# Two-layer attention block on 8 cores: reordered tail of the nonlocal layer (inverse sums, last exponents, one load of x)

### Which function is being tuned?

```
x: (4, 256, 64, 64) fp32; L = 4096 tokens per image, C = 256 channels

# layer 0
s     = groupnorm(x) * gate                      # gate: one factor per channel
theta, phi, g = theta_w @ s + b, phi_w @ s + b, g_w @ s + b      # 128 x 4096 each
attn  = softmax(theta^T phi, axis=-1)            # 4096 x 4096
x1    = x + s + out_w @ (g @ attn^T) + out_b

# layer 1: linear attention with 8 heads of 32, on groupnorm(x1)
q, k, v = w_qkv @ gn(x1);  q = softmax(q over head dim) * scale;  k = softmax(k over tokens)
y     = w_out @ ((k v^T)^T q) + b_out
out   = x1 + layernorm_c(y) * g
```

### What was edited?

The last row's four exponents (cells 124 to 127), and their flips, stood at steps 128, 130, 132 and 134 and now stand at 128, 130, 131 and 132. The inverse of unit 14 goes from step 131 to 130 and that of unit 15 from 139 to 137, each with its copy on ScalarE one step later; the last unit's sums go from steps 136 and 137 to 133 and 134. The residual part of block 6 on ScalarE goes from step 134 to 133, that of the last block from 138 to 139. The load of x for block 6 is issued behind the send of cell 124 instead of behind that of cell 120.

```diff
-    LAST_AFFINE_AT, LAST_SUMS_AT = 138, 136
+    LAST_AFFINE_AT, LAST_SUMS_AT = 139, 133
...
-    NL_LAST_AT, AFFINE_LAST_AT = 129, 134
+    NL_LAST_AT, AFFINE_LAST_AT = 129, 133
+    EXPS_LAST_AT = (128, 130, 131, 132)
+    INV_LAST_AT = (130, 137)
...
     def behind(self, s, lag):
-        last = CELLS - ROW_CELLS
-        if s - lag < last:
-            return [s - lag] if s >= lag else []
-        c, odd = divmod(s - lag - last, 2)
-        return [last + c] if not odd and c < ROW_CELLS else []
+        return [s - lag] if lag <= s < CELLS - ROW_CELLS + lag else []
+
+    def last_row(self, s):
+        return [CELLS - ROW_CELLS + c for c in range(ROW_CELLS) if self.EXPS_LAST_AT[c] == s]
 
     def flips(self, s):
-        early = [n for n in self.behind(s, self.FLIP_LAG) if n < CELLS - ROW_CELLS]
-        return early + [n for n in self.behind(s, self.EXP_LAG) if n >= CELLS - ROW_CELLS]
+        return self.behind(s, self.FLIP_LAG) + self.last_row(s)
...
     def inverses(self, s):
-        return [u for u in range(UNITS) if s == (self.INV_AT + u * UNIT_CELLS if u else self.INV_FIRST_AT)]
+        steps = [self.INV_AT + u * UNIT_CELLS for u in range(UNITS - 2)] + list(self.INV_LAST_AT)
+        steps[0] = self.INV_FIRST_AT
+        return [u for u in range(UNITS) if s == steps[u]]
...
             b, at = divmod(n - self.FETCH_AT, BLOCK)
-            if at == 0 and 0 <= b < self.KEPT:
+            if at == 0 and 0 <= b < self.KEPT - 1:
                 fetch_x(b + 1)
+            if n == CELLS - ROW_CELLS:
+                fetch_x(self.KEPT)
...
-            for n in self.behind(s, self.EXP_LAG):
+            for n in self.behind(s, self.EXP_LAG) + self.last_row(s):
                 exp(n)
```

### What did one profiled run look like?

The page is one execution under the profiler, slowest core; times in us unless marked ns, Lnnn a source line. Parts: engine busy times, 40 slices in busy tenths (PEclk is TensorE's granted clock), DMA queues, the critical chain, the costliest instruction groups (busy, mean ns, idle before and its releaser), DMA issues. The chain is left out here.

```text
span 564.4 us, 9212 instructions; the slowest of 8 cores (561.1 to 564.4 us)
## 1 busy us (share of the span) xinstructions
PE 525.6 (93%) x3222; PEld 467.0 (83%) x3222; DVE 466.0 (83%) x737; ACT 391.3 (69%) x600; POOL 343.5 (61%) x193
## 2 busy tenths in 40 slices
PE   0699999999999999999999999999997899999893
PEld 0577888999999999989999999998997789887872
DVE  3755889989889889879988988987987789888567
ACT  3434688878968877888886787788786735454453
POOL 5450018788978888979897888898880233333010
PEclk9999999999999999999999999999998999999998
DMA  8300788788888879888878887987986824422203
GB/s 214 121 1 1 225 242 191 209 226 201 198 213 227 216 166 254 218 189 243 214 194 210 205 233 175 240 218 193 245 214 165 249 93 76 76 38 38 39 19 130
DMA packets 114894, 96.18 MB, mean 170 GB/s; under 512 B 38304, under 2 KB 106144, under 8 KB 114848
## 3 DMA queue, kind: packets, MB, share of 16 engines
q1 hardware_dynamic: 114848, 95.60, 66.2%
HBM read 16.39 MB, written 8.39 MB: 44 GB/s over the span
## 5 line engine op out<-in xcount | busy, mean ns | idle before, releaser
L425 POOL TENSOR_TENSOR pT<-pT,ph 128x1024 fp32r<-128x1024 f32 x92 | 221.0, 2410 | 86.3 <-ACT ph L683 86.2
L869 DVE TENSOR_SCALAR_CACHE_REDUCE cells<-psA 128x1024 f32<-128x1024 f32 x128 | 154.3, 1205 | 35.7 <-PE psA L443 31.1
L879 DVE STREAM_TRANSPOSE cells<-cells 128x1024 f32<-128x1024 f32 x128 | 158.2, 1236 | 3.6 <-ACT cells L630 3.6
L683 ACT ACTIVATE ph<-pT 128x1024 fp32r<-128x1024 f32 x104 | 110.1, 1059 | 57.2 <-PE psO L530 43.7
L630 ACT ACTIVATE cells<-cells,nm 128x1024 f32<-128x1024 f32 x128 | 145.7, 1138 | 2.7 <-DVE nm L874 2.5
L528 PE MATMUL psO<-ph,gT_h 128*128 128x256 f32 x512 | 128.9, 284 | 0.3 <-ACT ph L683 0.3
L530 PE MATMUL psO<-ph,gT_l 128*128 128x256 f32 x512 | 128.3, 283 | 0.0
L439 PE MATMUL psA<-phi_h,th 128*128 128x512 f32 x256 | 103.2, 403 | 1.4 <-DVE phi_l L836 0.9
L528 PEld LDWEIGHTS psO<-ph,gT_h 128*128 128x128 f32 x512 | 97.9, 191 | 5.1 <-ACT ph L683 0.5
L530 PEld LDWEIGHTS psO<-ph,gT_l 128*128 128x128 f32 x512 | 97.7, 191 | 4.6
L443 PE MATMUL psA<-phi_l,th 128*128 128x512 f32 x256 | 100.5, 393 | 0.0
(11 more groups left out here) (194 smaller groups left out, 760.0 us busy)
## 6 DMA issues: line engine op xcount, KB each, us to landing
pT<-cells SPq DMA_DIRECT2D x512, 128.0 KB, 2.7
cells<-in_x SPq DMA_DIRECT2D x7, 512.0 KB, 10.6
xr<-in_x SPq DMA_DIRECT2D x7, 512.0 KB, 4.8
l_kT<-l_ke SPq DMA_DIRECT2D x28, 128.0 KB, 3.2
th_d<-th_out SPq DMA_DIRECT2D x6, 512.0 KB, 4.5
th<-th_d SPq DMA_DIRECT2D x6, 512.0 KB, 4.8
x_d<-xr SPq DMA_DIRECT2D x6, 512.0 KB, 3.8
l_xs<-x_d SPq DMA_DIRECT2D x6, 512.0 KB, 10.4
```

The source lines that it names most:

```text
L425: ins = pool.tensor_tensor(p, p.bitcast(F32), high.bitcast(F32), ALU.subtract)
L683: ins = act.activation(self.ph[:, m % 2, :, :].rearrange("p k (a q) -> p a k q", q=QB), self.turned(u, at).bitcast(F32), ACT.Copy)
L869: ts_(self.cell(n), self.score_tile(n), 1.0, None, ALU.mult, ALU.max, accum_out=self.mx[:, r % 2, c:c + 1]).then_inc(self.evaced, 1)
L879: dve.transpose(self.cell(n), self.cell(n)).then_inc(self.flipped, 1)
```

### How fast was the old version?

| | |
|---|---|
| median time of 3 runs | 568.6 us (568.13 to 576.52) |
| time of the profiled execution, its span on the slowest core | 566.1 us, 564.4 us |
| spans of the 8 cores | 561.1 to 564.4 us |
| busy share of the span: PE, DVE, ACT, POOL | 93%, 83%, 69%, 61% |
| DMA: share of 16 engines' span in the transfers' queue | 66.2% |
| one `prob_high` (ACT, 128x1024), one exponent (ACT), one flip (DVE) | 1059, 1138, 1236 ns |
| send of a cell: four transfers of 128 KB each, median issue to landing | 2.7 us |
| load of `xr`: 512 KB, median issue to landing | 4.8 us |

### Did it help?

Change in run time: -0.74%.

The changed kernel took 563.71 us (median of 6 runs, 563.07 to 565.37), the kernel before 568.37 us beside it: ratio 0.9926, 95% interval 0.9908 to 0.9944, so 4.2 us less (3.2 to 5.2). The profiled execution took 563.35 us; its cores span 559.0 to 561.6 us.

A forecast was written before the change was run, and what follows sets the result against it. The prediction took layer 0's drain as bound by TensorE's list, which stands still twice; removing the waits gives 3.3 + 2.0 = 5.3 us less, so 563.3 us, range 560.0 to 567.0.

The forecast's parts named there:

- the term for the first wait: Layer 0's drain, ahead of block 6's projection: inverse copy ahead of the waiting probability copy, with the load moved, gains 3.3 us.
- the gain from the moved load: Sync queue, layer 0's drain: load of x behind cell 124's sends lets that cell land about 0.6 us earlier.
- the plain shift of layer 1: Layer 1, after the drain: should keep its length and shift as a whole.
- TensorE's second wait: Layer 0's drain at 447.16, 2.29 us for unit 15's copy: most goes, about 2 us.
- The nearer exponents: End of layer 0: the last cell's earlier exponent and earlier sends may add one us to the gain.
- The slower outcome: Load of x lands after 438 us, ScalarE stands before it, later probability copies wait: gains gone, about 570 us.

### Why was the prediction right in the time and wrong in several of its steps?

The forecast was 563.3 us (560.0 to 567.0); 563.71 us was measured, 4.2 us less than before by the ratio 0.9926. The main cause of the gain is that TensorE no longer stands still for the copies of the last two units' inverses, and that its clock, which had fallen to half on some cores behind those waits, no longer falls there. Call the drain the time from the last copy-out of scores to the multiplication of the last unit by its inverse, on the mean of eight cores. With both inverses moved alone it went from 32.73 to 28.36 us, as short as in the whole change (28.29 to 28.85 us in two profiled executions), and no core fell to half clock in it, against five of eight before. In time, unit 14's inverse moved alone gave 0.0038 of it (ratio 0.9962), and putting unit 15's back in the changed kernel lost 0.0048 (0.9962 against 0.9914 beside it): together the 0.0086 of the whole. But the shorter drain pays in full only with the last row's exponents nearer as well: with both inverses moved and the exponents at their old steps the ratio was 0.9977 (0.9948 to 1.0006), with the exponents alone put back in the changed kernel 0.9980 (0.9948 to 1.0013). Moved alone, the exponents gave nothing (1.0001) and the drain was 34.02 us.

The steps that failed are the size of the term for the first wait, the gain from the moved load within it, and the plain shift of layer 1; the clock stood in no term. Point by point:

- **TensorE's first wait** (3.50 us ahead of the projection of block 6, for unit 14's copy behind a waiting probability copy): the mechanism was right, and the wait is gone. Its term, 3.3 us together with the moved load, was too large. Unit 14's inverse moved alone brought 2.2 us of time and 1.5 us of drain, of which 0.9 us on cores that kept full clock (30.41 us on three cores, against 31.35 on three before); put back in the changed kernel it cost 1.1 us of drain. The projection did start 3.1 us earlier, but TensorE then waited 1.5 us on the mean for cell 124's copy, and for unit 15's inverse as before. The term was also read on the core where the product behind the projection came latest, and whose clock had just fallen: it started 16.69 us behind the last copy-out there, 15.64 us on the mean of the cores. From the start of the projection to that product took 2.38 us there (432.33 to 434.71), and 1.48 us at full clock on another core of the same execution (430.12 to 431.60). The start forecast for it (431.4, so 13.4 us behind the last copy-out) came true, with 13.46 us on the mean of the changed kernel.
- **The load of x moved behind the sends**, counted at 0.6 us within that term: this step failed. With the load put back the kernel took 0.9916 of the time before, with it moved 0.9914. The copy that waits for cell 124 did start a little earlier with the load moved (12.09 and 12.25 us behind the last copy-out in two executions, 12.45 with it back), but the drain was the same within their spread (28.29 and 28.85 us, 28.48 with it back). On some cores ScalarE then waited for the load itself (0.85 us on the slowest core of the changed kernel); that the rest was lost there is not shown.
- **TensorE's second wait** (2.29 us, for unit 15's copy): the term of 2 us was about right. With unit 15's inverse put back the drain was 2.3 us and the time 2.7 us longer; on the five cores that kept full clock the drain was 1.6 us longer.
- **The nearer exponents**, said perhaps to add one microsecond by earlier sends: moved alone they brought nothing. Their worth lies behind the drain, as far as the profiled executions show. Layer 1's first operation needs the load of x1, and that is issued when the sync queue has done its sends of the turned cells; call the gap the time from the end of the drain to that operation, 3.10 us where nothing holds it. Once the inverses had shortened the drain, the load came too late: with the inverses alone four of eight cores waited 1.3 to 2.8 us for it, and the mean gap was 4.08 us. With the exponents nearer as well, in three executions, the sends ended 0.2, 0.8 and 1.0 us earlier and the mean gap was 3.56, 3.30 and 3.38 us (the first and the third with the load of x moved too, the second without).
- **Layer 1 keeps its length and shifts as a whole**: it nearly did. From its first operation to the end the mean of the cores was 110.05 us before and 110.3 us after. But its start gave back 0.46 us of the 3.88 us that the drain had gained, on the mean, and 1.7 us on the slowest core, by that wait for x1. On that core TensorE stood still for 2.42 us there, and its clock fell to half behind the wait. The sum did not have this step.
- **What the sum did not have on the other side is the clock.** Before, three cores kept full clock and had a drain of 31.35 us on the mean; three fell once (33.17 us) and two twice (34.13 us); after, none fell in the drain (28.85 us). So the schedule itself gave 2.5 us (3.1 us by the second execution, 28.29 us), and the falls before had cost 1.8 us on a core that had fallen once and 2.8 us on one that had fallen twice, 1.4 us on the mean of the eight. In the slow stretches the granted clock was 0.50, which is 1.2 of 2.4 GHz. The Trainium skill, page "TensorE: Matmul & The Clock Gate", section "What's actually happening", tells of a gate that halves TensorE's clock when the engine has been idle; the trace agrees in that each fall in the drain came in a wait or just behind one, though not each wait brought a fall (2.3 us ahead of the second projection on all eight cores before, and a fall on two).
- **The slower outcome**, in which ScalarE stands before the later load of x until past 438 us, came in small: it stood there 0.85 us, the longest of the eight cores, and the residual part started at 431.62 us.

That the forecast's 5.3 us and the measured 4.2 us are near each other is in part luck: the two terms were worth 2.5 to 3.1 us at full clock, a missing gain (the clock, 1.4 us on the mean) lay on one side, and a missing loss (the wait for x1, 0.5 us on the mean) on the other. At full clock the first term was worth 0.9 us and the second 1.6 (each inverse moved or put back by itself), so the larger one was taken for the smaller. On the mean of the cores the profiled span became 3.1 us shorter (563.2 to 560.1 us), at the lower end of what the timed runs of the slowest core gave (3.2 to 5.2 us).

What stays open: with both inverses alone the ratio was 0.9977, with the exponents put back 0.9980. The profiled executions (564.64 and 563.77 us) stood 2.35 and 1.48 us above that of the changed kernel run with the experiments (562.29 us), and the timed runs lost more, some 3.6 to 3.7 us by the ratios, with wide intervals. With both inverses alone the slowest core shows where time goes: a gap of 5.85 us, and behind it some 7 us at or near half clock, with 111.5 us from layer 1's first operation to the end. In five of seven more executions of that kernel the slowest core had a mean granted clock of 0.984 to 0.990 (in five of the changed kernel 0.990 to 0.996), which fits falls of that kind, but where in the span the clock fell there is not shown. With the exponents put back, block 6's residual part also stood ahead of the last cell's exponent, so that loss is not the exponents' steps alone. Whether loads of x1 issued ahead of the weights would win back the gap was not tried.

### What carries over to other kernels?

An item in an in-order list that another engine waits for, and that is ready, should stand ahead of an item that waits for a transfer: moving two short copies by one or two steps took 4.4 us off the drain, 1.4 us of it by the clock that no longer fell. When a drain is shortened, look at once at what the next stage loads and which queue it stands in: here the gain pays only as far as the sends end early enough for the next load, and a wait of 2.4 us for that load was followed by half clock on the slowest core. And when a wait of TensorE is priced on one core, look at its granted clock behind the wait and at the other cores: the same wait cost 1.8 us more where the clock fell.

### What did the runs show of the hardware that was not expected?

The same wait did not have the same consequence on all cores. Before, the waits ahead of block 6's projection were 2.4 to 3.5 us; the clock fell behind those of 3.50, 3.13, 2.95, 2.93 and 2.91 us and stayed at full behind 3.22, 2.71 and 2.35 us, so the length of the wait alone did not order the cores. Behind the second wait, 2.3 us on all eight cores, it fell on two; and with unit 14's inverse moved alone it fell behind waits of 1.78 and 1.82 us on two cores.

The issue of one and the same load of x, 512 KB, held the sync queue 0.58 to 0.60 us on all eight cores before, and in the changed kernel 0.58 to 0.60 us on four cores and 1.48, 1.96, 2.03 and 2.06 us on the other four, behind cell 124's sends.
